# Pairing the neighbour sums and folding degrees and output rows into seven rotating banks

**Trace summary.** How to read it: one execution, slowest core, us unless ns; L and a number is a source line. 1 busy time by engine, 2 the same in 40 slices (tenths; PEclk the granted TensorE clock), 3 DMA queues, 4 the chain that set the end, 5 groups by cost and what they waited for, 6 DMA issues and landing times.

```text
span 1520.7 us, 21796 instructions
## 1 busy us (share of the span) xinstructions
PE 1475.9 (97%) x6421; PEld 762.7 (50%) x6422; DVE 1054.3 (69%) x2305; ACT 1174.2 (77%) x2248; POOL 943.6 (62%) x936
## 2 busy tenths in 40 slices
PE   7999999999999999999999999999999999999897
PEld 3444444555555454555555555555555554554343
DVE  7999745667576576675765757667577676775876
ACT  5577720108888788889898897979988998998896
POOL 2113247777777777777777777777777777773000
PEclk9999999999999999999999999999999999999999
DMA  8969779999898888898888978888888888885101
GB/s 311 256 215 265 206 230 332 307 328 279 247 243 228 259 253 251 245 268 226 262 230 247 228 244 248 242 254 231 242 223 246 244 242 251 234 241 144 36 14 41
DMA packets 210883, 353.40 MB, mean 232 GB/s; under 512 B 105482, under 2 KB 105482, under 8 KB 210754
## 3 DMA queue, kind: packets, MB, share of 16 engines
q0 software_dynamic: 70560, 231.27, 52.7%
q1 hardware_dynamic: 140204, 120.73, 27.4%
HBM read 295.79 MB, written 39.62 MB: 221 GB/s over the span
## 4 chain that ended last, share of the span: by engine, by line
PE 88%; POOL 5%; issue 3%; DMA 2%; DVE 1%; ACT 0%; POOLq 0%; DVEq 0%; ACTq 0%; SPq 0%
PE f_ps L994 21%; PE f_ps L995 21%; PE f_ps L807 20%; PE agg_ps L889 11%; PE agg_ps L891 11%; POOL rows L759 4%; DMA rows<-node_table,idx 1%; PE side_ps L934 1%; PE agg_ps L803 1%; PE side_ps L803 1%; PE f_ps L889 1%; PE f_ps L891 1%; DVE acc L1440 0%; DMA x1T<-hsx 0%; POOL node_j L728 0%
## 5 line engine op out<-in xcount | busy, mean ns | idle before, releaser
L759 POOL DMA_INDIRECT rows<-node_table,idx x882 | 896.2, 1016 | 295.2 <-issue 257.8
L1088 ACT ACTIVATE f_ps<-f_ps,ratio 128x512 f32<-128x512 f32 (+2 forms) x1303 | 776.6, 673 | 126.4 <-PE f_ps L995 122.4
L994 PE MATMUL f_ps<-x1T,tern 128*128 128x512 f16 (+2 forms) x1144 | 415.5, 367 | 8.1 <-DMA x1T<-hsx 2.5
L995 PE MATMUL f_ps<-x1T,tern 128*128 128x512 f16 (+2 forms) x1144 | 415.3, 367 | 0.0
L889 PE MATMUL agg_ps<-rows,hot 128*128 128x512 f16 x846 | 323.6, 383 | 13.7 <-DMA rows<-node_table,idx 8.2
L891 PE MATMUL agg_ps<-rows,hot 128*128 128x512 f16 x846 | 321.1, 380 | 0.0
L1440 DVE SCALAR_TENSOR_TENSOR acc<-f_ps,scl,acc 128x512 f32<-128x512 f32 (+2 forms) x143 | 102.3, 716 | 180.8 <-PE f_ps L995 120.4
L994 PE MATMUL f_ps<-hT,tern 128*128 128x512 f16 (+2 forms) x572 | 208.1, 367 | 0.4 <-DVE f_ps L1432 0.2
L995 PE MATMUL f_ps<-hT,tern 128*128 128x512 f16 (+2 forms) x572 | 208.0, 367 | 0.0
L889 PEld LDWEIGHTS agg_ps<-rows,hot 128*128 128x128 f16 x846 | 119.5, 141 | 123.2 <-issue 39.3
L995 PEld LDWEIGHTS f_ps<-x1T,tern 128*128 128x128 f16 x1144 | 112.2, 98 | 124.5 <-issue 1.8
(11 more groups left out here) (176 smaller groups left out, 1703.0 us busy)
## 6 DMA issues: line engine op xcount, KB each, us to landing
rows<-node_table,idx POOLq DMA_INDIRECT x882, 4.7
hsx<-own_rows SPq DMA_DIRECT2D x49, 256.0 KB, 4.0
hsx<-in_x SPq DMA_DIRECT2D x48, 256.0 KB, 5.3
out_nodes<-work SPq DMA_DIRECT2D x48, 256.0 KB, 3.8
xj<-xnt_rows SPq DMA_DIRECT2D x26, 256.0 KB, 4.6
node_table<-work SPq DMA_DIRECT2D x25, 256.0 KB, 3.4
acc<-own_rows SPq DMA_DIRECT2D x23, 256.0 KB, 5.6
own_rows<-acc SPq DMA_DIRECT2D x23, 256.0 KB, 5.7
```

Of the source, the lines that this page charges most:

```text
L759: pool.indirect_dma_start(out=rows[:, j, :], out_offset=None, in_=table[:, :], in_offset=bass.IndirectOffsetOnAxis(ap=of[:, j:j + 1], axis ...
L994: pe.matmul(to, lhs, parts[0], start=g == 0, stop=False, skip_group_check=True)
L995: pe.matmul(to, lhs, parts[1], start=False, stop=True, skip_group_check=True).then_inc(p_ff, 1)
L1088: act.activation(ps, ps, ACT.Copy, scale=ratio[:, w if up else 2, j:j + 1]).then_inc(a_scaled, 1)
```

**Starting point.**

| | before |
|---|---|
| median of 3 runs | 1520.36 us (1519.85 to 1524.06) |
| profiled execution, its own time | 1523.14 us |
| span of the profile | 1520.7 us |
| TensorE busy | 1475.9 us, 97% |
| ScalarE busy | 1174.2 us, 77% |
| VectorE busy | 1054.3 us, 69% |
| GpSimd busy | 943.6 us, 62% |
| TensorE in the chain that ended last | 88% |

**Reference program.**

```python
x = x + gnn(layernorm(x), src, dst, ...)
#   deg   = segment_sum(1, dst);  agg = segment_sum(x[src], dst)      # 50000 edges
#   h     = x @ W_self + b_self + (agg / max(deg, 1)) @ W_neigh
#   h     = layernorm(h) * gamma + beta;  h = where(h >= 0, h, alpha * h);  returns h + x
x = x + ffn(layernorm(x), w_gate, w_up, w_down)
#   weights quantized to {-1, 0, 1} times a scale for each group of 128 inputs
#   h = silu(x @ gate.T) * (x @ up.T);  returns h @ down.T            # 512 -> 1408 -> 512
```

**Change tried.** There are seven feed-forward banks in the rotation instead of six, and `side_ps` is gone. The degree of a block from 5 on, and the output rows of every block, become jobs of one step that take whichever bank comes free. The degree job may come from 0.06 of its block's slot on, an output job from 0.1 of a slot after the last "down" step of its chunk, and then one each 0.4 of a slot. The bank's next job waits for VectorE to have read the degree (`v_inv`) or the output rows (`v_out`). The neighbour sums stood at ticks 2, 2, 3, 4 ... 10, 10, 11 ... 17; now they stand in pairs at ticks 1, 3, 5 ... 17.

```diff
-    LANES = 6
+    LANES = 7
-    GROUPS_OF = {"up": KT, "down": FT, "own": KT, "out": 1}
+    GROUPS_OF = {"up": KT, "down": FT, "own": KT, "out": 1, "deg": 1}
+    OUT_FROM, OUT_EVERY, DEG_FROM = 0.1, 0.4, 0.06
...
-                if held_sums == (CHUNKS - 1, "down", 1, 1):
-                    outs_left += range(FIRST[-1], BLOCKS)
+                if held_sums and held_sums[1] == "down" and held_sums[2:] == (1, 1):
+                    outs_left += [(pos + OUT_FROM + OUT_EVERY * j if held_sums[0] < CHUNKS - 1 else 0, FIRST[held_sums[0]] + j)
+                                  for j in range(SIZE[held_sums[0]])]
...
-                if outs_left:
-                    b = outs_left.pop(0)
+                if deg_left and deg_left[0] + DEG_FROM <= pos:
+                    b = deg_left.pop(0)
+                    job = (CHUNK_OF[b], "deg", b, 0)
+                elif outs_left and (outs_left[0][0] <= pos or not sums_left):
+                    b = outs_left.pop(0)[1]
                     job = (CHUNK_OF[b], "out", b, 0)
...
     for j in range(STEPS):
-        AGG_AT[2 + j * (TICKS - 2) // STEPS].append(j)
+        AGG_AT[1 + 2 * (j // 2)].append(j)
...
-        agg_ps, side_ps = bank("agg_ps"), bank("side_ps")
+        agg_ps = bank("agg_ps")
         f_ps = [bank(f"f_ps{i}") for i in range(LANES)]
...
             def degree(b):
                 pe.wait_ge(v_degs, 3 * (b + 1))
-                after(pe, v_inv, b)
-                after(pe, v_out, turned_back[0])
-                pe.matmul(side_ps[:, 0:1], degs[:, :], ones[:, 0:1], start=True, stop=True).then_inc(p_deg, 1)
+                ...
+                pe.matmul(deg_bank(b)[:, 0:1], degs[:, :], ones[:, 0:1], start=True, stop=True).then_inc(
+                    p_ff if b in DEG_SID else p_deg, 1)
...
-            def turn_out(b, degrees):
+            def turn_out(b):
...
                 if c < CHUNKS - 1:
                     pe.wait_ge(a_dn, KT * (c + 1))
-                    after(pe, v_out, b)
-                    pe.wait_ge(v_inv, degrees)
-                    turned_back[0] = b + 1
...
                     elif pkind == "out":
                         pe.wait_ge(v_out, pi + 1)
+                    elif pkind == "deg":
+                        pe.wait_ge(v_inv, pi + 1)
...
-                    if k == 6 and 0 < t < BLOCKS:
+                    if k == 6 and 0 < t < FROM_LANES:
                         degree(t)
-                    if (t, k) in TURN_AT:
-                        turn_out(TURN_AT[t, k], min(t + 1, BLOCKS))
```

More of the change, by code:

```diff
@@ L108, in build @@
     pos, own_free, outs_left = 5.12, [0] * (FROM_LANES + XJR - 1) + [5.6], []
-    while sums_left or outs_left or any(in_bank):
+    deg_left = list(range(FROM_LANES, BLOCKS))
+    while sums_left or outs_left or deg_left or any(in_bank):
         turn += 1
@@ L145, in build @@
                 own_free[NTH_LATER[i] + XJR] = pos + 0.25
-            pos += (2 if kind == "own" else 1 if kind == "out" else 0.58 if c == 0 else SIZE[c] / 4) / (PACE if t < BLOCKS - FT else EVEN)
+            pos += (2 if kind == "own" else 0 if kind == "deg" else int(c == CHUNKS - 1) if kind == "out" else 0.58 if c == 0 else SIZE[c] / 4) / (PACE if t < BLOCKS - FT else EVEN)
     assert not own_left
@@ L204, in build @@
                for s, (c, kind, i, g, w, bank_of) in enumerate(FSTEPS) if kind == "own")
[L207 to L216, removed]
     OUT_SID = {i: s for s, (c, kind, i, g, w, bank_of) in enumerate(FSTEPS) if kind == "out"}
-    assert list(OUT_SID) == list(range(FIRST[-1], BLOCKS))
+    assert list(OUT_SID) == list(range(BLOCKS))
     ADD_AT = {}
     for b, s in OUT_SID.items():
-        assert s > LAST_DOWN[-1]
+        c = CHUNK_OF[b]
+        assert s > LAST_DOWN[c] and (c == CHUNKS - 1 or s < min(SID[c + 1, "down", 0, FT - 1, w] for w in range(2)))
+        assert AT_OF[s] < (b + X1R, 16), (b, AT_OF[s])
         ADD_AT.setdefault(min(s + 3, NSTEPS - 1), []).append(b)
+    DEG_SID = {i: s for s, (c, kind, i, g, w, bank_of) in enumerate(FSTEPS) if kind == "deg"}
+    assert list(DEG_SID) == list(range(FROM_LANES, BLOCKS))
+    DEG_AT = {s + 3: b for b, s in DEG_SID.items()}
+    assert all((b, 1) <= AT_OF[s] and AT_OF[s + 3] <= (b, 17) for b, s in DEG_SID.items()), [(b, AT_OF[s]) for b, s in DEG_SID.items()]
     SLOTS = max(AT)[0] + 1
@@ L372, in build @@
         hit = [tern32[0:EP, w, 0:BLOCKS * NSEG].rearrange("p (b s) -> p b s", b=BLOCKS) for w in (1, 2)]
-        YB = LANES
+        YB = LANES - 1
         own_ps = f_ps[LANES - 1]
-        t_ps, y_ps = [agg_ps, side_ps], f_ps
+        t_ps, y_ps = [agg_ps, f_ps[YB]], f_ps[0:YB]
+        deg_ps = f_ps[YB - 1]
         h, t2, neg, x1s = work[:, 0], work[:, 1], work[:, 2], work[:, 3]
@@ L421, in build @@
                              "v_own"))
-        p_used, p_deg, p_sd, p_own, p_ff, p_t4 = (
-            sem(n) for n in ("p_used", "p_deg", "p_sd", "p_own", "p_ff", "p_t4"))
+        p_used, p_deg, p_sd, p_own, p_ff = (
+            sem(n) for n in ("p_used", "p_deg", "p_sd", "p_own", "p_ff"))
         a_xx, a_neg, a_x1s, a_hi1, a_scaled, a_silu, a_hi, a_dn = (
@@ L434, in out_bank, with deg_bank, degrees_summed @@
         def out_bank(b):
-            return f_ps[FSTEPS[OUT_SID[b]][5]] if b in OUT_SID else side_ps
+            return f_ps[FSTEPS[OUT_SID[b]][5]]
+        def deg_bank(b):
+            return f_ps[FSTEPS[DEG_SID[b]][5]] if b in DEG_SID else deg_ps
+        def degrees_summed(eng, b):
+            if b in DEG_SID:
+                eng.wait_ge(p_ff, DEG_SID[b] + 1)
+            else:
+                eng.wait_ge(p_deg, b + 1)
         EARLY = len(HELD_IN)
@@ L704, in _ @@
                         load_own(t + 2)
-                    if (t, k) in ADD_TICK:
-                        store_out(ADD_TICK[t, k])
             for b in range(BLOCKS - 4, BLOCKS):
@@ L872, in degree @@
                 pe.wait_ge(v_degs, 3 * (b + 1))
-                after(pe, v_inv, b)
-                after(pe, v_out, turned_back[0])
-                pe.matmul(side_ps[:, 0:1], degs[:, :], ones[:, 0:1], start=True, stop=True).then_inc(p_deg, 1)
+                if b == 0:
+                    n = max(i for i in range(BLOCKS) if y_ps[i % YB] is deg_ps)
+                    pe.wait_ge(a_yhi, n + 1)
+                    pe.wait_ge(v_ylo, n + 1)
+                if b < FROM_LANES:
+                    after(pe, v_inv, b)
+                pe.matmul(deg_bank(b)[:, 0:1], degs[:, :], ones[:, 0:1], start=True, stop=True).then_inc(
+                    p_ff if b in DEG_SID else p_deg, 1)
             def sum_step(b, j):
@@ L898, in held_part @@
                     if d < KT:
-                        n = max(i for i in range(BLOCKS) if f_ps[i % YB] is held_bank(d))
+                        n = max(i for i in range(BLOCKS) if y_ps[i % YB] is held_bank(d))
                         pe.wait_ge(a_yhi, n + 1)
@@ L917, in own_part @@
                     mm.then_inc(p_own, 1)
-            turned_back = [0]
-            def turn_out(b, degrees):
+            def turn_out(b):
                 c = CHUNK_OF[b]
@@ L934, in turn_out @@
                     mm = pe.transpose(out_bank(b)[:, k * P:(k + 1) * P], yT[:, k, t * P:(t + 1) * P], identf[:, :])
-                mm.then_inc(p_t4 if c < CHUNKS - 1 else p_ff, 1)
+                mm.then_inc(p_ff, 1)
             def step(s):
@@ L960, in step @@
                         pe.wait_ge(v_own, FROM_LANES)
+                    if f_ps[bank_of] is deg_ps:
+                        pe.wait_ge(v_inv, FROM_LANES)
                 else:
@@ L976, in step @@
                 if kind == "out":
-                    turn_out(i, BLOCKS)
+                    turn_out(i)
+                    return
+                if kind == "deg":
+                    degree(i)
                     return
@@ L1100, in step @@
                     act.wait_ge(p_ff, s + 1)
-                    after(act, p_t4, FIRST[c])
+                    if c:
+                        act.wait_ge(p_ff, OUT_SID[FIRST[c] - 1] + 1)
                     act.activation(yT[:, 2 * i + w, 0:width], ps, ACT.Copy, scale=scl[:, 2, j:j + 1]).then_inc(a_dn, 1)
@@ L1298, in count_edges @@
                 dve.wait_ge(v_hot, b + 1)
-                after(dve, p_deg, b)
+                if b:
+                    degrees_summed(dve, b - 1)
                 for lo, hi in ((0, 44), (44, 88), (88, P)):
@@ L1394, in degree_ratio @@
             def degree_ratio(b):
-                dve.wait_ge(p_deg, b + 1)
+                degrees_summed(dve, b)
                 after(dve, v_h0, b - 1)
                 chain_done()
-                chain(dve.tensor_scalar(inv[:, 2:3], side_ps[:, 0:1], 1.0, osc[:, 0:1], ALU.max, ALU.mult))
+                chain(dve.tensor_scalar(inv[:, 2:3], deg_bank(b)[:, 0:1], 1.0, osc[:, 0:1], ALU.max, ALU.mult))
                 chain_done()
@@ L1415, in add_out @@
                 i, n = nth_out(b)
[L1416 to L1419, removed]
+                dve.wait_ge(p_ff, OUT_SID[b] + 1)
```

(8 more changed lines are left out.)

**Effect.** Slower: a run takes 0.92% more time than it did.

The changed kernel takes 1533.57 us (median of 10 runs, 1529.66 to 1539.35) against 1519.96 us (median of 10, 1516.62 to 1524.06). The ratio is 1.0092 (95% interval 1.0076 to 1.0109): it is slower. The profiled execution of after took 1531.68 us, with a span of 1529.5 us, 8.8 us above the span of before. This execution lies near the fast end of its runs, and that of before (1523.14 us) near the slow end of its own, so the two traces show less of the difference than the medians do.

A forecast was written before the change was run, and what follows sets the result against it. The prediction took TensorE to set the time, so gains only where it stands still: 1520.4 us, less 6.2 gained, plus 1.0 for the last chunk's input and 2.6 at the turns, gives 1517.8 us, between 1509 and 1526.

The forecast's parts named there:

- the expected gain: TensorE's idle stretches: 3.4 us of idle time, about 1 us of lost clock and 1.84 us before an output transpose, 6.2 us.
- this term: Turn between two blocks' sums: TensorE waits where VectorE reads `agg_ps` late, mean 0.06 us over some 44 blocks, 2.6 us.
- the margin of one turn: From VectorE's read end at 1071.56 to the next block's first sum at 1072.96: 1.4 us, 0.5 us left after the change.
- The idle time between 380 and 400: First chunk, short matmuls outrun the rescaling: 2.9 us idle, about half of it taken by the seventh bank.
- The wait of 1.84 us before an output transpose: At the shared bank: 1.84 us go, since the transpose no longer waits for the last degree.
- The waits for a rescaling between 1410 and 1430: 3.9 us idle there; the seventh bank gives each rescaling one more step of 0.43 us and takes about half.
- a wait of this kind: At the last chunk's input, which the change doesn't bring sooner: some gain comes back as a wait, 1 us.
- The adverse case: VectorE, its list reordered, is 0.3 us late at each of 44 turns: 13 us, total 1527 us; slower had chance 0.24.

**Why the prediction was wrong.**

The prediction was 1517.8 us, between 1509 and 1526; the kernel took 1533.57 us. Of the 15.8 us between them about 8.4 lie in what the shorter turn between two blocks costs, and about 7.4 in the expected gain.

**The main cause is the first sum of each block, one tick earlier.** One bank holds the sums of all blocks in turn, and VectorE must read it before the next block's first sum may overwrite it. TensorE executes its list in order, so when that first sum comes too soon the feed-forward work behind it waits as well. The median distance from the start of a block's last sum to the start of the next block's first fell from 2.81 to 1.97 us, and TensorE's waits at this place rose from 5.4 us (9 times) to 11.5 us (14 times); each ends 0.09 to 0.11 us after VectorE's read. With the sums put back to their old ticks and everything else of the change kept, the kernel took 1522.62 us and these waits were 1.6 us. With only the first two sums a tick early, it took 1532.27 us. With all sums in pairs but from tick 2 on, it took 1522.72 us. So the turn costs it, and pairing does not.

**The failed step was the size of this term.** The prediction named the mechanism and read the margin of one turn rightly: about 0.9 us of 1.4 us would go (measured: 0.84 us). It then took a mean loss of 0.06 us a block, 2.6 us in all, with no row behind the 0.06. The runs give 1533.57 - 1522.62 = 11 us, or 0.25 us for each of 44 blocks. The one turn it read was an easy one: VectorE started the read 0.30 us after the end of the last sum. Over 44 turns of the trace of before, the read started 0.81 us after that end on average, more than 0.2 us after it in 29, and in 9 of them TensorE already waited, before any tick was taken away. The 5.4 us of waits named "issue" before the sums were in the list of waits, and were that same margin at its end.

A mean margin would have misled as well. The 44 times from the end of the read to the next sum have a mean of 0.87 us, and 0.10 us of it passes even where the sum waited for the read. That leaves 0.77 us for the 0.84 us that goes: 0.07 us a turn, 3 us in all. The 0.84 us has to be taken off turn by turn. Adding up what falls below 0.10 us gives 15 us over 24 turns, as an estimate from the trace of before, where the new places alone cost 20 us. The same count on the trace with seven banks and the sums put back gives 9 us over 13 turns, where the runs give 11 us.

**The expected gain of 6.2 us did not come.** With the sums at their old ticks the seven banks and their jobs took 1522.62 us against 1519.6 us, ratio 1.0011 (0.9995 to 1.0026), where about 1515 us was expected. Three points of it:

- The idle time between 380 and 400 did fall, from 2.9 to 0.5 us. But the prediction put it down to rescaling, and it was not that: 2.48 us of it were one wait for gathered rows, which no bank can shorten.

```profile
397.38 0.43 PE L889 MATMUL agg_ps<-rows,hot 128*128 128x512 f16 x1 [2.48 <-DMA rows<-node_table,idx]
```

- The wait of 1.84 us before an output transpose in the shared bank was read as one for the last degree. It was one for VectorE's read of the output rows before it: that read ended at 1402.32, and the transpose started at 1402.42.

```profile
1401.64 0.68 DVE L1421 TENSOR_TENSOR work<-side_ps,x 128x512 f32<-128x512 f32 x1
```

It went from this bank, and waits of the same kind took its place in the rotation. An output job is read by VectorE late, and TensorE comes back to that bank after seven steps; around 1410 it now waits 1.42 and 2.07 us for just that. The waits for a rescaling between 1410 and 1430 fell from 1.7 to 0.6 us, in the direction that was expected of the seventh bank.

- The last chunk begins earlier in TensorE's list: by the static list, 44 feed-forward steps of earlier chunks stand behind its first one, where there were 33. With both kinds of job in six banks it is 37, so seven of the eleven steps come with the seventh bank. TensorE reaches the last chunk 31.8 us after the last neighbour sum instead of 39.9 us, and waits 3.39 us for the transposing transfer of the last `x1T` in the trace of after. The granted clock falls:

```profile
1437.08 0.57 PE L1010 MATMUL f_ps<-x1T,tern 128*128 128x490 f16 x1 [3.39 <-DMA x1T<-hsx]
...
1430.00:1450.00 20.00, 15.97 (x62) 6.45 (x61) 12.04 (x19) 12.85 (x22) 0.00 (x0) 0.83 0.14 40
```

Both rows are of after. The windows row shows 4 of 20 us idle and a granted clock of 0.83, which is a part of the stretch at the lower of the two levels (1.2 of 2.4 GHz); the long matmul of 0.57 us is one of these. The same wait of 3.4 us stands ahead of the last chunk's first step in all four traces with seven banks, and in none of the four with six. From the last sum to the end the kernel takes 127.7 us instead of 123.1 us. The prediction had taken 1 us for a wait of this kind.

Something that the prediction did not name stands against this. With the sums at their old ticks the time from the last sum to the end is 127.3 us, and yet the kernel is only 3 us slower than before. Its waits at the turn are 1.6 us instead of 5.4 us, and they are 1.0 to 2.7 us in all four traces that have output rows as jobs and the long turn. Waits of a neighbour sum for gathered rows fell too in this trace (8.2 to 4.6 us), so how much of the time up to the last sum the new order gave back is not shown.

**What was right:** the work of TensorE did not change (busy 1477.0 against 1475.9 us), so that its waits and its clock moved the end, and the turn between two blocks was the danger. The adverse case, 0.3 us at each turn, came near the 0.25 us measured, but not by its reason. It had VectorE late because its list is in another order. In the traces with the changed kernel's order VectorE was earlier at the read (0.61 us after the last sum's end on average, against 0.81 us before); what cost the time was the tick taken away. And at 1527 us it kept the full gain of 6.2 us, which did not come.

The way from the symptom to the cause was close to the one that the Trainium skill describes in Perfetto Trace Analysis, Optimization Strategy: find the gaps on the engine whose time counts and determine the semaphore that it waits on and which instruction updates it. Here the list of waits named nothing for these gaps, and the start times of the two engines took the place of the semaphore. There the skill also says that the same gap repeating can mean that there is not enough SBUF or PSUM for the next tile. This case's traces agree as far as they go: 14 gaps, all at the one bank that has no second; that a second bank for the sums would remove them was not run.

**What to carry to other kernels.**

Before moving work earlier on a saturated in-order engine, find what must have left the buffer it writes, and take the margin from every repeat in the trace, not from one and not from their mean: subtract the shift from each and add up what falls short. Where some repeats already wait, the rest of the distribution stands close behind, and a tick taken from the margin (0.84 us here) costs a part of itself at each repeat (0.25 us). Look also at what an idle stretch waits for before counting it as gain. A freed bank is worth what it covers: here it paid for most of what the jobs put into the rotation cost and gave nothing beyond, and by taking the next chunk's work forward it uncovered a transfer at the end.

**What the runs showed that was not expected.**

- The new places of the sums cost more alone (1539.59 us, waits of 21.0 us before the first sums) than with seven banks (1533.57 us, 11.5 us). VectorE's read started 0.82 us after the last sum's end on average in the first and 0.61 us in the second. This goes with the output rows as jobs: the average is 0.81 and 0.82 us in the two traces with output rows at fixed ticks, and 0.41 to 0.61 us in the six with output rows as jobs, also with six banks and with the degrees outside the rotation (0.59 us). Which of the steps moved by it matters was not tested.
- With six banks, the degrees as jobs, one 128x1 matmul each, cost 9.6 us (1534.05 against 1524.45 us), though the waits named for them were 2.5 us. The matmul is there in both kernels, so the cost is that of its place in the rotation; the way of it stays open.
- Four matmuls in a row into one accumulating bank kept the usual distance of 0.22 us from start to start. With the pairs from tick 2 the kernel took 1522.72 us, with the sums spread 1522.62 us.
